# Four conditioned layers in one program: setup loads and small activations put in another order

## The diff under test

Setup's loads go to two queues (SyncE and ScalarE); tokens come in four pieces, right after one mask. Row biases come after the masks' writes, and the weights of layers 1 to 3 after the gates' write; these three, the spread of the fully-masked flags and the gates' write are awaited where they are used, through semaphores of the program. VectorE handles masks first, statistics second, layer 0's tables last; GpSimd makes the other tables. A 128x1 activation on a spare tile (`prepare`) stands for each function ahead of its use: the next function right after the square root, and the square root at the end of a stage. In attention 0 and 1 the masks of the first two groups are read first, and the first keys are written ahead of the queries' reads.

```diff
@@ setup, sync
+            sp.dma_start(mask1[:], io.mask1)
+            for i in range(X_PIECES):
+                piece = slice(NB // X_PIECES * i, NB // X_PIECES * (i + 1))
+                sp.dma_start(m.x[:, piece, :], io.x[piece].rearrange("b t d -> t b d")).then_inc(x_in[i], 16)
             sp.dma_start(m.w0[:], io.w0).then_inc(s.w_in, 16)
             sp.wait_ge(s.masks, 1)
             sp.dma_start(m.mask_scratch..., mask_bias[:]).then_inc(s.scratch, 16)
             sp.dma_start(m.masked_scratch, all_masked[:]).then_inc(s.scratch, 16)
+            sp.dma_start(m.rows[:], io.rows.partition_broadcast(128)).then_inc(s.rows_in, 16)
+            sp.wait_ge(s.scratch, 32)
             sp.dma_start(m.all_masked[:]..., m.masked_scratch...).then_inc(m.loads.spread, 16)
+            sp.wait_ge(s.gates, 1)
+            sp.dma_start(m.gate_scratch, gates[:]).then_inc(m.loads.gates, 16)
+            sp.dma_start(m.w1[:], io.w1).then_inc(m.loads.w1, 16)
+            sp.dma_start(m.w2[:], io.w2).then_inc(m.loads.w2, 16)
+            sp.dma_start(m.w3[:], io.w3).then_inc(m.loads.w3, 16)
-            sp.wait_ge(s.spread, 16)
-            sp.wait_ge(s.w_in, 64)
+            sp.wait_ge(s.w_in, 16)
@@ setup, scalar
+            nc.scalar.dma_start(mask0[:], io.mask0)
+            nc.scalar.dma_start(cond[:], io.cond_t)
+            nc.scalar.dma_start(mod_w[:], io.mod_w)
+            nc.scalar.dma_start(m.cols[:], io.cols)
+            prepare(nc, m, ACT.Silu)
             nc.scalar.activation(silu_cond[:], cond[:], ACT.Silu).then_inc(s.silu, 1)
+            prepare(nc, m, ACT.Sqrt)
@@
+def prepare(nc, m, function):
+    nc.scalar.activation(m.spare[:, m.spares:m.spares + 1], m.eps[:], function)
+    m.spares += 1
@@ deviation (start of each stage, scalar)
         nc.scalar.activation(m.dev[:], m.stats[:, :, 1], ACT.Sqrt, bias=m.eps[:]).then_inc(s.dev, 1)
+    prepare(nc, m, function)
@@ attention8, sync
+            for u in range(2):
+                masks(u)
             for u in range(NG):
                 sp.dma_start(qs.rearrange("s p t -> p s t"), q_parts[:]).then_inc(s.q_out, 16)
+                if u == 0:
+                    sp.wait_ge(s.k_split, 1)
+                    sp.dma_start(ks.rearrange("s p t -> p s t"), k_parts[:]).then_inc(s.k_out, 16)
                 ...
+                sp.wait_ge(s.q_out, 16 * (u + 1))
+                rows(qs, q_stack[p], 0, stack[p])
+                if u > 0:
+                    sp.wait_ge(s.k_split, u + 1)
+                    sp.dma_start(ks.rearrange("s p t -> p s t"), k_parts[:]).then_inc(s.k_out, 16)
+                sp.wait_ge(s.k_out, 16 * (u + 1))
+                rows(ks, k_stack[p], 1, stack[p])
```

More of the change, by code:

```diff
@@ L42 @@
 MASKED = float(2 ** 100)
+X_PIECES = 4
 SCALE8 = DH ** -0.5
@@ L100, in setup @@
         mods = sb("mods", [128, len(MODS), NB])
-        scale1 = sb("scale1", [128, len(MODS), NB])
         gates = sb("gates", [NB, 2 * D])
@@ L112, in setup, with col, mod @@
         gate_ps = ps("gate_ps")
-        s = sems(ctx, nc, "setup", "mod_in", "x_in", "mask_in", "w_in", "made", "silu", "mod_mm", "mods",
+        s = sems(ctx, nc, "setup", "cond_in", "mod_in", "x_in0", "x_in1", "x_in2", "x_in3", "rows_in", "mask_in", "w_in", "made", "others", "silu", "mod_mm", "mods",
                  "tables", "gates", "masks", "bn", "stats", "scratch", "spread", "chain")
+        x_in = s.x_in0, s.x_in1, s.x_in2, s.x_in3
         block = ctx.enter_context(nc.Block())
+        def col(name):
+            return m.cols[:, COL[name][0]:COL[name][0] + 1]
+        def mod(name):
+            return mods[:, MODS.index(name), :]
         @block.sync
         def _(sp):
[L119 to L124, removed]
             sp.dma_start(mask1[:], io.mask1).then_inc(s.mask_in, 16)
+            for i in range(X_PIECES):
+                piece = slice(NB // X_PIECES * i, NB // X_PIECES * (i + 1))
+                sp.dma_start(m.x[:, piece, :], io.x[piece].rearrange("b t d -> t b d")).then_inc(x_in[i], 16)
             sp.dma_start(m.w0[:], io.w0).then_inc(s.w_in, 16)
[L127 to L131, removed]
             sp.wait_ge(s.masks, 1)
@@ L134, in _ @@
             sp.dma_start(m.masked_scratch, all_masked[:]).then_inc(s.scratch, 16)
-            sp.wait_ge(s.scratch, 48)
+            sp.dma_start(m.rows[:], io.rows.partition_broadcast(128)).then_inc(s.rows_in, 16)
+            sp.wait_ge(s.scratch, 32)
             sp.dma_start(m.all_masked[:].rearrange("p b l -> p (b l)"),
-                         m.masked_scratch.rearrange("b l -> (b l)").partition_broadcast(128)).then_inc(s.spread, 16)
-            sp.wait_ge(s.spread, 16)
-            sp.wait_ge(s.w_in, 64)
+                         m.masked_scratch.rearrange("b l -> (b l)").partition_broadcast(128)).then_inc(m.loads.spread, 16)
+            sp.wait_ge(s.gates, 1)
[4 more added lines that the diff above has]
+            sp.wait_ge(s.w_in, 16)
         @block.gpsimd
         def _(pool):
+            nc.gpsimd.memset(m.eps[:], 1e-5).then_inc(s.made, 1)
             nc.gpsimd.memset(m.ident[:], 1.0).then_inc(s.made, 1)
@@ L147, in _ @@
             nc.gpsimd.memset(m.ones64[:], 1.0).then_inc(s.made, 1)
-            nc.gpsimd.memset(m.eps[:], 1e-5).then_inc(s.made, 1)
             pool.wait_ge(s.made, 6)
@@ L170, in _ @@
                 nc.gpsimd.memset(m.v_pad[p][:], 0.0)
+            pool.wait_ge(s.mods, 1)
+            nc.gpsimd.tensor_scalar(m.a2[:], mod("l2_scale"), 1.0, col("l2_sn_g"), ALU.add, ALU.mult).then_inc(s.others, 1)
+            nc.gpsimd.tensor_scalar(m.b2[:], mod("l2_scale"), 1.0, col("l2_sn_b"), ALU.add, ALU.mult).then_inc(s.others, 1)
+            nc.gpsimd.tensor_scalar(m.a1[:], mod("l1_scale"), 1.0, 0.1, ALU.add, ALU.max).then_inc(s.others, 1)
+            nc.gpsimd.tensor_scalar(m.a3[:], mod("l3_scale1"), 1.0, None, ALU.add).then_inc(s.others, 1)
+            nc.gpsimd.tensor_scalar(m.a3m[:], mod("l3_scale2"), 1.0, None, ALU.add).then_inc(s.others, 1)
+            nc.gpsimd.tensor_copy(m.b1[:], mod("l1_shift")).then_inc(s.others, 1)
+            nc.gpsimd.tensor_copy(m.b3[:], mod("l3_shift1")).then_inc(s.others, 1)
+            nc.gpsimd.tensor_copy(m.b3m[:], mod("l3_shift2")).then_inc(s.others, 1)
+            pool.wait_ge(s.others, 8)
+            nc.gpsimd.tensor_tensor(m.b2[:], m.b2[:], mod("l2_shift"), ALU.add).then_inc(s.others, 1)
+            nc.gpsimd.tensor_scalar(m.a1[:], m.a1[:], 10.0, col("l1_norm_w"), ALU.min, ALU.mult).then_inc(s.others, 1)
         @block.scalar
         def _(act):
-            act.wait_ge(s.mod_in, 64)
+            nc.scalar.dma_start(mask0[:], io.mask0).then_inc(s.mask_in, 16)
+            nc.scalar.dma_start(cond[:], io.cond_t).then_inc(s.cond_in, 16)
+            nc.scalar.dma_start(mod_w[:], io.mod_w).then_inc(s.mod_in, 16)
+            nc.scalar.dma_start(m.cols[:], io.cols).then_inc(s.mod_in, 16)
+            act.wait_ge(s.made, 1)
+            prepare(nc, m, ACT.Silu)
+            act.wait_ge(s.cond_in, 16)
             nc.scalar.activation(silu_cond[:], cond[:], ACT.Silu).then_inc(s.silu, 1)
+            prepare(nc, m, ACT.Sqrt)
         @block.tensor
@@ L179, in _ @@
             pe.wait_ge(s.silu, 1)
-            pe.wait_ge(s.mod_in, 64)
+            pe.wait_ge(s.mod_in, 32)
             for i, name in enumerate(MODS):
@@ L192, in _ @@
                 nc.vector.memset(m.top[p][:], 0.0)
+            dve.wait_ge(s.mask_in, 32)
+            nc.vector.tensor_scalar(valid[:, 0, :], mask0[:], 0.0, None, ALU.not_equal).then_inc(s.chain, 1)
+            nc.vector.tensor_scalar(valid[:, 1, :], mask1[:], 0.0, None, ALU.not_equal).then_inc(s.chain, 1)
+            dve.wait_ge(s.chain, 2)
+            nc.vector.tensor_reduce(some[:], valid[:], AX.X, ALU.max).then_inc(s.chain, 1)
+            nc.vector.tensor_scalar(below[:], valid[:], -1.0, MASKED, ALU.add, ALU.mult).then_inc(s.chain, 1)
+            dve.wait_ge(s.chain, 4)
+            nc.vector.tensor_copy(mask_bias[:, 0, :], below[:, 0, :]).then_inc(s.chain, 1)
+            nc.vector.tensor_scalar(mask_bias[:, 1, :], below[:, 1, :], some[:, 1:2], None, ALU.mult).then_inc(s.chain, 1)
+            nc.vector.tensor_scalar(all_masked[:, 0:1], some[:, 0:1], -1.0, MASKED, ALU.add, ALU.mult).then_inc(s.chain, 1)
+            nc.vector.tensor_scalar(all_masked[:, 1:2], some[:, 1:2], SCALE8, None, ALU.mult).then_inc(s.masks, 1)
+            for i in range(X_PIECES):
+                dve.wait_ge(x_in[i], 16)
+                for b in range(NB // X_PIECES * i, NB // X_PIECES * (i + 1)):
+                    nc.vector.bn_stats(bn[:, b, :], m.x[:, b, :]).then_inc(s.bn, 1)
+            dve.wait_ge(s.bn, NB)
+            for b in range(NB):
+                nc.vector.bn_aggr(m.stats[:, b, :], bn[:, b, :]).then_inc(s.stats, 1)
             c0 = COL["mod_b"][0]
@@ L199, in _ @@
             gate_bias = m.rows[0:NB, ROWS.index("l3_bg1") * D:(ROWS.index("l3_bg2") + 1) * D]
+            dve.wait_ge(s.rows_in, 16)
```

(59 more changed lines are left out.)

## What the kernel has to compute

```python
# layer 0: rotary attention, 16 heads of 8, mask; gelu mlp; scale and shift from cond
h = layer_norm(x) * (1 + scale(cond)) + shift(cond)
x = x + softmax(rot(q(h)) @ rot(k(h)).T * 8 ** -0.5, mask0) @ v(h) @ wo
x = x + gelu(h2 @ ff_w1) @ ff_w2
# layer 1: the same with an rms norm, mask1, silu(cond), gated silu mlp
# layer 2: linear attention over 16 heads of 8, then silu output block
# layer 3: attention with 16 heads of 64, gated by cond, and gelu mlp
```

## The kernel as it stood

| what | value |
|---|---|
| median of 3 runs | 1385.45 us (1384.62 to 1390.35) |
| the profiled execution's own time | 1382.44 us |
| its span | 1380.4 us |
| granted TensorE clock, mean | 0.949 |
| PE, DVE, ACT, POOL busy | 83%, 57%, 45%, 21% of the span |
| first stage after setup starts at | 33.27 us |
| first attention-0 scores on PE | 67.82 us |
| tokens' load, issue to landing | 13.3 us |
| layer 3 weights' load (2560 KB), issue to landing | 13.0 us |

### Profiler output for the unedited kernel

One profiled execution on the slowest core, in us unless ns is written; L12 is line 12 of the kernel. 1 busy time (PEld: TensorE's weight loads), 2 busy tenths in 40 slices (PEclk: granted clock), 3 DMA queues, 4 the chain that ended last, 5 costly groups with the idle time before them and its releaser, 6 DMA issues. The chain is left out here.

```text
span 1380.4 us, 34890 instructions
## 1 busy us (share of the span) xinstructions
PE 1144.5 (83%) x13802; PEld 805.5 (58%) x13802; DVE 784.5 (57%) x1583; ACT 627.7 (45%) x1064; POOL 283.0 (21%) x297
## 2 busy tenths in 40 slices
PE   1589998689478988599786589999999999998498
PEld 1256666456246666456475456666666666666366
DVE  5368887623257777635477645565555555555322
ACT  0344443354345453343275764454555444543153
POOL 5434533011323332001163410000000000000131
PEclk9889999989679999999898799999999999999799
DMA  7344343000345453000100111111111111111101
GB/s 256 83 106 95 91 110 82 3 0 1 70 98 113 93 117 75 2 1 1 61 2 0 47 79 45 32 32 40 34 30 34 42 30 30 33 43 31 31 24 38
DMA packets 38351, 73.70 MB, mean 53 GB/s; under 512 B 8096, under 2 KB 24928, under 8 KB 34656
## 3 DMA queue, kind: packets, MB, share of 16 engines
q1 hardware_dynamic: 38240, 72.13, 21.0%
HBM read 40.59 MB, written 14.73 MB: 40 GB/s over the span
## 5 line engine op out<-in xcount | busy, mean ns | idle before, releaser
L535 DVE TENSOR_REDUCE top<-att_s_ps 128x8 f32<-128x1024 f32 x128 | 156.2, 1220 | 73.0 <-PE att_s_ps L672 73.0
L1679 PE MATMUL att_m_ps<-att_ht,w 128*128 128x256 f32 x512 | 122.4, 393 | 12.8 <-ACT att_ht L1515 12.8
L457 ACT ACTIVATE att_probs<-att_t_ps,all_masked_cols 128x1024 f32<-128x1024 f32 x64 | 71.3, 1113 | 114.5 <-PE att_t_ps L699 114.5
L455 ACT ACTIVATE att_probs<-att_t_ps,all_masked_cols 128x1024 f32<-128x1024 f32 x64 | 71.3, 1114 | 108.5 <-PE att_t_ps L699 108.5
L1679 PEld LDWEIGHTS att_m_ps<-att_ht,w 128*128 128x128 f32 x512 | 90.4, 191 | 37.0 <-ACT att_ht L1515 15.4
L1598 DVE RECIPROCAL att_recip<-att_sum_ps 128x512 f32<-128x512 f32 x32 | 107.3, 3353 | 3.0 <-PE att_sum_ps L1747 1.0
L1538 ACT ACTIVATE att_probs<-att_t_ps 128x512 f32<-128x512 f32 x128 | 71.3, 599 | 82.2 <-PE att_t_ps L1723 82.0
L1522 ACT COPY att_qk<-att_m_ps 128x512 f32<-128x512 f32 x128 | 74.9, 585 | 69.9 <-PE att_m_ps L1679 69.9
L1719 PEld LDWEIGHTS att_t_ps<-att_qk 64*128 64x128 f32 x1024 | 77.8, 187 | 44.9 <-issue 28.3
L1719 PE MATMUL att_t_ps<-att_qk 64*128 64x128 f32 x1024 | 95.3, 304 | 0.4 <-DVE att_top_t L1582 0.4
L1498 POOL TENSOR_TENSOR tokens<-tokens,att_gated_bias 128x256 f32 (+1 forms) x16 | 11.7, 730 | 406.1 <-DVE att_xn L282 406.0
(11 more groups left out here) (235 smaller groups left out, 2278.3 us busy)
## 6 DMA issues: line engine op xcount, KB each, us to landing
att_spread<-att_recip SPq DMA_DIRECT2D x256, 64.0 KB, 2.0
q_scratch<-att_q_parts SPq DMA_DIRECT2D x16, 384.0 KB, 2.6
q_stack<-q_scratch SPq DMA_DIRECT2D x32, 192.0 KB
k_scratch<-att_k_parts SPq DMA_DIRECT2D x16, 384.0 KB, 6.1
k_stack<-k_scratch SPq DMA_DIRECT2D x32, 192.0 KB
q_stack<-q_scratch SPq DMA_DIRECT2D x32, 128.0 KB
k_stack<-k_scratch SPq DMA_DIRECT2D x32, 128.0 KB
gates_l<-gate_scratch SPq DMA_DIRECT2D x1, 4096.0 KB, 11.9
```

Source lines behind the costliest of these rows:

```text
L455: e = nc.scalar.activation(out, scores_in, ACT.Exp, scale=m.all_masked[:, n:n + 1, 1])
L535: nc.vector.tensor_reduce(top[n % 2][:].rearrange("p (r k) -> p r k", r=2)[:, :, QUAD * half:QUAD * (half + 1)], s_ps[:].rearrange("p (r h ...
L1679: last = nc.tensor.matmul(m_ps[i % 2][:, C * k:C * (k + 1)], m.w3[:, at:at + 128], ht[:], start=True, stop=True)
```

## Timing with the edit

Change in run time: -1.5%.

The changed kernel took 1365.41 us (median of 4 runs, 1364.23 to 1368.07) beside 1385.03 us for the kernel before; the ratio is 0.9848, 95% interval [0.9828, 0.9867], so about 20 us or 1.5% less. The forecast was 1359 us, with 1351 to 1368 as range. The profiled execution took 1364.92 us with a span of 1363.2 us and a mean granted clock of 0.951.

A forecast was written before the change was run, and what follows sets the result against it. Gains were expected only where engines stand still, with PE or DVE pacing elsewhere: 11 - 1 + 9 + 7.5 = 26.5 us off 1385.45 us, so 1359 us, range 1351 to 1368.

The forecast's parts named there:

- the sum of 26.5 us: Whole kernel: 11 for setup, minus 1 for rotary, plus 9 for first keys, plus 7.5 for table loads.
- Setup: forecast 11 us less: Setup: masks first, last token piece at 12 us, so stage one starts near 22 instead of 33.27 us, 11 us earlier.
- two megabytes ahead of the tokens: Setup before the change: tokens took 13.3 us from issue at 2.87 us, behind two megabytes of other loads.
- Later weights in front of the rotary table: Setup: the rotary table queues behind about 3.8 MB of later weights, so 1 us is taken back.
- First keys: Start of two attentions: keys written ahead of query reads, mask rows moved away, 4.5 us less per layer, 9 us.
- Table loads: Eight stage starts: preloading removes 10.2 us; next function's load costs about 0.9 us in three stages; 7.5 us net.
- The step that the later loads give nothing: Stages' later table loads: those replaced lie beside matmuls that pace, so removing them gives nothing.
- Attention 3 was taken as unmoved: Outside setup, first two eight-wide attentions' starts and stage starts, PE or DVE paces the work and nothing moves.

## Review

### Why the forecast of 1359 us was near and 6 us too low

The main cause of the 20 us is two gains of about 7 to 8 us each. The first stage starts at 26.5 instead of 33.27 us, because setup no longer takes the token statistics last and no longer waits for the spread of the fully-masked flags. And ScalarE's table loads, 1.28 us each, are taken while it idles. The keys' earlier write adds about 4.6 us by the traces. The time fell in the range, but the sum of 26.5 us counted too much for setup and for the keys, and took as unmoved a stage that became longer.

- **Setup: forecast 11 us less, measured 7 to 8. This step failed.** It took the first stage to start near 22 us; it started at 26.5 us, 6.7 us earlier than before. With setup alone put back the kernel took 1375.57 us, ratio 0.9906 against 0.9848, 8.0 us more. The forecast named both things that ended setup, the late statistics and the awaited spread. Before the change the statistics were done at 30.67 us and the spread landed near 32.4 us, so the spread came last. The step left out what would hold VectorE's masks at their new place; before the change they took 1.5 us. But their new place lies beside GpSimd's memsets of the query tiles, and three operations that took 0.2 to 0.3 us took 3.4 to 3.7 us, up to the memsets' ends. With GpSimd waiting for the masks they fell back, the first stage's reciprocal came 3.2 us earlier and the kernel took 4.2 us less (1361.74 against 1365.89 us). The VectorE Performance Modes section of the Trainium skill's Advanced Engine Details and Errata says that GpSimd's instructions and VectorE's two-port ones block each other; the trace agrees as far as it goes, as only casts and scalings were held, and with the later memsets eight bn_stats took 1.62 us beside the very memsets, as quick as elsewhere. Which ports an instruction used no run shows. The trace of the kernel before had a sign of it: a scaling of 128x384 at 16.75 us took 1.83 us and ended at 18.58 us, just behind GpSimd's last memset (18.37 us). What is left of the miss was not tested alone; the trace shows GpSimd making ten small tables from 22.50 to 25.67 us, after the statistics, when VectorE's were done at 23.97 us, and setup ends with them. The step also put two megabytes ahead of the tokens in the kernel before; it was 1.7 MB.
- **Later weights in front of the rotary table: 1 us given back. Nothing came of it.** The table landed 8.8 us after its issue instead of 2.0 us, and VectorE's first rotation waited for it, but the second came 9.43 us after the reciprocal against 8.68 us before the change, and the difference is what the exponential's load behind the square root costs ScalarE there (1.39 against 0.62 us to its first normalization). From the first reciprocal to the first scores it took 32.5 us with the new setup and 32.7 us with the old.
- **First keys: 4.5 us less in each of two layers. The direction held, the size was half.** The step looked at the late key write (issued 3.9 us after the keys were split in layer 1) and the mask rows in front of the key reads, and had no term for what the reads themselves take. Before the change 5.9 to 6.1 us passed from the key write's issue to the key reads. Without that the key reads start sooner, but they then stand right behind the query reads, and 1536 KB have to be moved before the first scores. With the order alone put back, the key reads started 6.8 us later in the first layer and the scores only 2.7 us later. From the first query read to the first scores it took 13.9 us with the new order and 16.2 us with the old, 2.3 us less a layer in the mean (1.2 and 2.1 us between the changed kernel and the one before). With the first query reads cut to 6 of 96 rows, and nothing else moved, the scores came 4 us earlier in each layer: moving the query rows is 4 of those 14 us. What makes up the rest stays open.
- **Table loads: 7.5 us net. Near in size, wrong in a part.** With no load taken ahead the kernel took 1376.56 us, ratio 0.9907, 8.2 us more (6.8 against a repeat of the changed kernel). The step that the later loads give nothing was wrong for two stages: without the preloads the linear stage was 2.5 and the gated stage 2.4 us longer, which is two loads each. The profile without preloads was 11.4 and 9.3 us longer than the two of the changed kernel, so that the nearness of 7.5 us is in part luck. The ScalarE: Activation LUTs page of the Trainium skill, section What ACT_TABLE_LOAD costs, gives a load as about 1283 ns; the rows show 1283 ns.
- **Attention 3 was taken as unmoved; in the profiles it became 2.3 us longer, although it lost a 1.28 us load.** The granted clock shows where a part of it arose. These are stretches of 4 us that begin 4 us after the stage's first reciprocal, before and after (start and end, length, then busy time and count of TensorE's multiplications and weight loads, VectorE, ScalarE and GpSimd, granted clock, DMA share, GB/s):

```profile
794.40:798.40 4.00, 4.00 (x17) 3.17 (x16) 1.28 (x3) 2.03 (x4) 0.00 (x0) 0.83 0.91 393
```

```profile
774.29:778.29 4.00, 4.00 (x11) 3.11 (x11) 0.85 (x2) 1.17 (x2) 0.00 (x0) 0.50 0.93 401
```

In that stretch TensorE ran at 0.83 in the mean before and at 0.50, its 1.2 GHz level, after the change: 11 multiplications instead of 17. The last copy of the first group's values began 807.44 - 790.40 = 17.0 us after the reciprocal before and 789.13 - 770.29 = 18.8 us after the change, 1.8 us later. The rest of the 3.6 us (2.3 us and the load that is gone) is not explained. All seven profiles of the changed kernel and its variants, the one without preloads too, show 0.50 or 0.51 in that stretch, so it is not the preloads. But the kernel before has one profile only, and that the change moved the clock's rise, and by which part, was not shown.

The sum by what was measured is 7.3 us for setup and 7.5 us for the table loads (each the mean of its worth against the two series of the changed kernel, 8.0 and 6.6, 8.2 and 6.8 us), 4.6 us for the keys, less 1.8 us in attention 3: 17.6 us, against 17.2 us between the two profiles and 19.6 us between the medians. Each worth is a difference of two ratios and is known to some 4 us, and the gain of the keys is 1.4 to 2.8 us by the times and 6.0 us by the lengths of the two attention stages. So the close agreement of the sum is in part chance.

### What to carry to other kernels

Before an operation is moved in time, look at what the other engines do at its new place: a 0.27 us operation next to a long memset of GpSimd became 3.67 us and took back about a third of what setup's new order had to give. A wait that is removed in front of a queue gives only what the queue was idle; add up first the bytes that are still ahead of the awaited transfer. Taking ScalarE's table loads into its idle ends of stages is cheap and was worth 7 to 8 us in 1385 by the times, most where the second load had stood on the path too. And look for what a stage waits for last: here it was not the work of an engine but a small transfer whose write had taken 6.6 us beside the weights' loads.

### What the runs showed of the hardware that was not expected

- VectorE's tensor_scalar (fp32 to fp32 and fp32 to bf16) and cast were held until GpSimd's memset of 128x4096 bf16 ended, 3.4 to 3.7 us instead of 0.2 to 0.3 us. With the memsets later, tensor_scalar was held by one of 128x2048 fp32 too (1.29 us instead of 0.22 us, to 19.36 us, when the memset ended at 19.32 us). Not held were bn_stats (1.62 us for 8 beside the memsets of 128x4096 bf16, 6.25 us for 32 mostly beside those of 128x2048 fp32) and, beside the latter, bn_aggr (2.22 us for 32).
- The granted clock after an idle stretch of some 8 to 9 us did not rise at the same point of the stage: TensorE's gap before attention 3 was 8.9 us before and 7.6 us after the change, and yet the clock stayed at 1.2 GHz longer after it. This rests on one profile of the kernel before, against seven of the changed kernel and its variants.
